# A Mixture-of-Experts stage whose small matmuls are padded to 128 x 128

**Trace summary.** One profiled execution on the slowest core, in us unless ns is written; L12 is line 12 of the kernel. 1 busy time (PEld: TensorE's weight loads), 2 busy tenths in 40 slices (PEclk: granted clock), 3 DMA queues, 4 the chain that ended last, 5 costly groups with the idle time before them and its releaser, 6 DMA issues.

```text
span 837.6 us, 13305 instructions
## 1 busy us (share of the span) xinstructions
PE 798.4 (95%) x4712; PEld 570.7 (68%) x4712; DVE 566.8 (68%) x1354; ACT 517.4 (62%) x938; POOL 187.3 (22%) x204
## 2 busy tenths in 40 slices
PE   5599999999999999999999999999998999999996
PEld 2366667777777777777677777667766676666664
DVE  4455776576477557648756764876597878898874
ACT  2377686677757757776876767687355544444442
POOL 1000100010010001001001100012144457766665
PEclk9699999999999999999999999999999999999998
DMA  4806005004201500420140044000000000000000
GB/s 128 254 4 148 1 20 134 1 1 100 65 1 27 127 1 4 102 51 26 34 118 2 1 103 125 1 14 1 13 1 1 1 25 26 26 0 26 14 14 25
DMA packets 19714, 36.97 MB, mean 44 GB/s; under 512 B 3040, under 2 KB 3616, under 8 KB 19520
## 3 DMA queue, kind: packets, MB, share of 16 engines
q1 hardware_dynamic: 19648, 36.12, 16.6%
HBM read 8.85 MB, written 2.10 MB: 13 GB/s over the span
## 4 chain that ended last, share of the span: by engine, by line
PE 81%; DVE 11%; issue 3%; ACT 3%; DMA 1%; POOL 1%; SPq 0%; POOLq 0%; DVEq 0%; ACTq 0%
PE ob L321 15%; PE tb L310 15%; PE sc L299 13%; PE sc L441 8%; PE mcb L375 7%; PE mcb L369 5%; PE mcb L357 4%; PE mab L341 3%; DVE pt L899 2%; PE mab L345 1%; PE tb L466 1%; PE ob L479 1%; PE ob L482 1%; PE ob L480 1%; DVE score L838 1%
## 5 line engine op out<-in xcount | busy, mean ns | idle before, releaser
L700 DVE TENSOR_REDUCE nmax<-sc 128x1 f32<-128x1024 f32 x128 | 156.6, 1224 | 135.5 <-PE sc L299 135.0
L538 ACT COPY pt<-tb 128x512 f32<-128x512 f32 x256 | 151.1, 590 | 142.7 <-PE tb L310 142.0
L310 PE MATMUL tb<-ident,prob 128*128 128x128 f32 x1024 | 161.0, 280 | 5.1 <-ACT pt L538 4.2
L299 PE MATMUL sc<-kst,qst 128*128 128x512 f32 x512 | 152.4, 420 | 9.4 <-DMA qst<-parts 9.4
L310 PEld LDWEIGHTS tb<-ident,prob 128*128 128x128 f32 x1024 | 115.8, 141 | 60.5 <-issue 37.8
L545 ACT ACTIVATE prob<-sc,nmax 128x1024 f32<-128x1024 f32 x128 | 145.0, 1132 | 8.5 <-DVE nmax L700 8.5
L321 PE MATMUL ob<-pt,v 128*64 128x256 f32 x1024 | 138.1, 391 | 1.2 <-ACT att L551 0.4
L1139 POOL TENSOR_SCALAR ve<-mv 128x4 f32<-128x4 f32 x48 | 15.1, 314 | 524.1 <-DVE mv L710 340.9
L299 PEld LDWEIGHTS sc<-kst,qst 128*128 128x128 f32 x512 | 88.4, 193 | 21.1 <-DMA qst<-parts 9.6
L321 PEld LDWEIGHTS ob<-pt,v 128*64 128x64 f32 x1024 | 62.9, 136 | 41.0 <-issue 22.5
L441 PE MATMUL sc<-kst,qst 128*128 128x512 f32 x256 | 86.8, 420 | 0.0
(11 more groups left out here) (139 smaller groups left out, 1109.7 us busy)
## 6 DMA issues: line engine op xcount, KB each, us to landing
qst<-parts SPq DMA_DIRECT2D x64, 256.0 KB, 4.2
kst<-parts SPq DMA_DIRECT2D x64, 128.0 KB, 2.3
xn<-x_in SPq DMA_DIRECT2D x8, 256.0 KB, 2.9
out<-pt SPq DMA_DIRECT2D x8, 256.0 KB, 2.0
x<-x_in SPq DMA_DIRECT2D x3, 512.0 KB, 6.2
cw<-c_w SPq DMA_DIRECT2D x2, 515.0 KB, 5.2
tab<-tables SPq DMA_DIRECT2D x1, 1024.0 KB, 6.8
tab<-moe_w SPq DMA_DIRECT2D x2, 512.0 KB, 5.5
```

The lines of the kernel that those rows point to most:

```text
L299: last = nc.tensor.matmul(sc[h][:, kh * HALF:(kh + 1) * HALF], qst[par][h][:, low, qt * P:(qt + 1) * P], kst[par][h][:, kh * HALF:(kh + 1) ...
L310: last = nc.tensor.transpose(tb[:, i * P:(i + 1) * P], prob[h][:, kt * P:(kt + 1) * P], ident[:])
L538: nc.scalar.copy(pt[q % 2][:, h, 4 * fill:4 * fill + 4, (qt % 2) * P:(qt % 2 + 1) * P], tb[:].rearrange("p (k c) -> p k c", c=P)).then_inc ...
L700: nc.vector.tensor_reduce(nmax[:, u % 4:u % 4 + 1], sc[h][:], AX.X, ALU.max, negate=True).then_inc(max_done, 1)
```

**Starting point.**

- median of 3 runs: 841.14 us (838.16 to 842.43)
- span of the profiled execution: 837.6 us
- TensorE matmul busy: 798.4 us, 95% of the span
- VectorE busy: 566.8 us, 68%
- ScalarE busy: 517.4 us, 62%
- GpSimd busy: 187.3 us, 22%
- TensorE in the chain that ended last: 81%
- combine matmul's share of that chain (L466, bank tb): 1%

**Reference program.**

```python
# MoE: xt is (4096, 128), 16 experts of inner width 64, top 4
scores = sigmoid(xt @ gate_w.T)
_, idx = top_k(scores + gate_b, 4)
w = take_along_axis(scores, idx); w = 2.5 * w / sum(w)
comb = zeros((T, 16)).at[arange(T)[:, None], idx].add(w)
for e in range(16):                       # a scan
    gate, up = split(xt @ w13[e].T, 2)
    y = y + comb[:, e, None] * ((silu(gate) * up) @ w2[e].T)
gate, up = split(xt @ w13_s.T, 2)         # the shared expert, inner width 64
y = y + (silu(gate) * up) @ w2_s.T
x = layernorm(x + y)
```

**Modification.** The combine's operands get 128 rows in place of 32; the added ones are zero. `cat` is 128 columns wide, zeroed once past the first 32, so its transpose writes 128 rows. The shared expert's gate and up weights are padded to 128 columns each, and its down weights to 128 rows. The vector, scalar and GpSimd operations on its products then cover 128 partitions.

```diff
-        w13 = [tab[:, i, :] for i in range(2)] + [sb("w13s", [P, 2 * INTER])]
+        w13 = [tab[:, i, :] for i in range(2)] + [sb("w13s", [P, 2 * P])]
-        w2s = sb("w2s", [INTER, D])
+        w2s = sb("w2s", [P, D])
-        sel = sb("sel", [2 * EXPERTS, PAIRS, P], F32R)
+        sel = sb("sel", [P, PAIRS, P], F32R)
-        cat = sb("cat", [P, HT, 2 * EXPERTS], F32R)
-        combt = [sb(f"combt{i}", [2 * EXPERTS, MT], F32R) for i in range(2)]
+        cat = sb("cat", [P, HT, P], F32R)
+        combt = [sb(f"combt{i}", [P, MT], F32R) for i in range(2)]
...
+                    if g == 0:
+                        pe.wait_ge(cat_zeroed, 1)
                     pe.wait_ge(cat_done, g + 1)
                     pe.wait_ge(m_read, 3 * g + 2)
                     for t in range(HT):
-                        last = nc.tensor.transpose(mbank[0:2 * EXPERTS, t * P:(t + 1) * P], cat[:, t, :].bitcast(F32), ident[:])
+                        last = nc.tensor.transpose(mbank[:, t * P:(t + 1) * P], cat[:, t, :].bitcast(F32), ident[:])
...
-                rows = P if p < PAIRS else INTER
-                cols = slice(col * rows, (col + 1) * rows)
+                cols = slice(col * P, (col + 1) * P)
                 for w, xs, first, end in ((whi, xhi, True, False), (wlo, xhi, False, False), (whi, xlo, False, True)):
-                    last = nc.tensor.matmul(bank[0:rows], w[p][:, cols], xs[par], start=first, stop=end)
+                    last = nc.tensor.matmul(bank[:], w[p][:, cols], xs[par], start=first, stop=end)
...
-                nc.tensor.matmul(ybank[:], hi, hxhi[s][0:rows], start=p == 0, stop=False)
-                nc.tensor.matmul(ybank[:], lo, hxhi[s][0:rows], start=False, stop=False)
+                nc.tensor.matmul(ybank[:], hi, hxhi[s], start=p == 0, stop=False)
+                nc.tensor.matmul(ybank[:], lo, hxhi[s], start=False, stop=False)
                 pe.wait_ge(hxlo_done, e + 1)
-                nc.tensor.matmul(ybank[:], hi, hxlo[s][0:rows], start=False, stop=p == PAIRS).then_inc(down_done, 1)
+                nc.tensor.matmul(ybank[:], hi, hxlo[s], start=False, stop=p == PAIRS).then_inc(down_done, 1)
...
-                    nc.scalar.copy(combt[par][:], mbank[0:2 * EXPERTS, :]).then_inc(m_read, 1)
+                    nc.scalar.copy(combt[par][:], mbank[:]).then_inc(m_read, 1)
...
             nc.vector.memset(epsneg[:], -0.5).then_inc(consts_set, 1)
+            nc.vector.memset(cat[:, :, 2 * EXPERTS:].bitcast(F32), 0.0).then_inc(cat_zeroed, 1)
```

More of the change, by code:

```diff
@@ L114, in program @@
         act2 = sb("act2", [P, CHUNKS, HALF])
-        w13 = [tab[:, i, :] for i in range(2)] + [sb("w13s", [P, 2 * INTER])]
+        w13 = [tab[:, i, :] for i in range(2)] + [sb("w13s", [P, 2 * P])]
         w2e = sb("w2e", [P, PAIRS, D])
-        w2s = sb("w2s", [INTER, D])
+        w2s = sb("w2s", [P, D])
         gwt, gb = sb("gwt", [P, EXPERTS]), sb("gb", [P, EXPERTS])
         iota = sb("iota", [P, EXPERTS])
-        sel = sb("sel", [2 * EXPERTS, PAIRS, P], F32R)
-        self32 = act2[0:2 * EXPERTS, 0:2, :].rearrange("p a (b c) -> p (a b) c", c=P)
+        sel = sb("sel", [P, PAIRS, P], F32R)
+        self32 = act2[:, 0:2, :].rearrange("p a (b c) -> p (a b) c", c=P)
         xin = [xn1[:, i * HT:(i + 1) * HT, :] for i in range(2)]
@@ L142, in program @@
         whi, wlo = ([*(qst[0][i][:, k, j * 2 * P:(j + 1) * 2 * P] for i in range(2) for j in range(PAIRS // 2)),
-                     kst[0][k][:, 0:2 * INTER]] for k in range(2))
-        w2shi, w2slo = (kst[0][k][0:INTER, 2 * P:3 * P] for k in range(2))
+                     kst[0][k][:, 0:2 * P]] for k in range(2))
+        w2shi, w2slo = (kst[0][k][:, 2 * P:3 * P] for k in range(2))
         xhi = [kst[0][i][:, HALF:SEQ] for i in range(2)]
@@ L181, in program @@
         gate_step, route_step, cat_done = sem("gate_step"), sem("route_step"), sem("cat_done")
+        cat_zeroed = sem("cat_zeroed")
         whi_done, split_done, xhi_done, xlo_done = sem("whi_done"), sem("split_done"), sem("xhi_done"), sem("xlo_done")
@@ L653, in gate_silu @@
                 e, s = STAGES * g + p, (par + p) % 2
-                rows = P if p < PAIRS else INTER
                 act.wait_ge(g_filled, e + 1)
                 after(act, gu_done, e - 1)
-                nc.scalar.activation(sg[s][0:rows], gbank[s][0:rows], ACT.Silu).then_inc(sg_done, 1)
+                nc.scalar.activation(sg[s], gbank[s], ACT.Silu).then_inc(sg_done, 1)
             def hx_high(e):
                 g, p, s = e // STAGES, e % STAGES, e % 3
-                rows = P if p < PAIRS else INTER
                 if p < PAIRS:
@@ L667, in hx_high @@
                 after(act, down_done, e - 2)
-                nc.scalar.copy(hxhi[s][0:rows], hx[s][0:rows]).then_inc(hxhi_done, 1)
+                nc.scalar.copy(hxhi[s], hx[s]).then_inc(hxhi_done, 1)
             def sum_out(g):
@@ L891, in up_mul @@
                     after(dve, hxlo_done, e - 2)
-                nc.vector.tensor_tensor(dst[0:rows], ubank[s][0:rows], sg[s][0:rows], ALU.mult).then_inc(gu_done, 1)
+                nc.vector.tensor_tensor(dst, ubank[s], sg[s], ALU.mult).then_inc(gu_done, 1)
             def weigh(g, par, p):
@@ L901, in hx_low @@
             def hx_low(e):
-                s, rows = e % 3, P if e % STAGES < PAIRS else INTER
+                s = e % 3
                 dve.wait_ge(hxhi_done, e + 1)
                 dve.wait_ge(hxlo_done, e)
-                nc.vector.tensor_tensor(hxlo[s][0:rows], hx[s][0:rows], hxhi[s][0:rows].bitcast(F32), ALU.subtract).then_inc(hxlo_done, 1)
+                nc.vector.tensor_tensor(hxlo[s], hx[s], hxhi[s].bitcast(F32), ALU.subtract).then_inc(hxlo_done, 1)
             def finish(g, par, part):
@@ L985, in _ @@
             W13_PARTS = [(qst[0][0][:, 0], qst[0][0][:, 1]), (qst[0][1][:, 0], qst[0][1][:, 1]),
-                         (kst[0][0][:, 0:2 * INTER], kst[0][1][:, 0:2 * INTER])]
+                         (kst[0][0][:, 0:2 * P], kst[0][1][:, 0:2 * P])]
             def split_w13(i):
@@ L1176, in hx_low @@
             def hx_low(e):
-                s, rows = e % 3, P if e % STAGES < PAIRS else INTER
+                s = e % 3
                 pool.wait_ge(hxhi_done, e + 1)
-                nc.gpsimd.tensor_tensor(hxlo[s][0:rows], hx[s][0:rows], hxhi[s][0:rows].bitcast(F32), ALU.subtract).then_inc(hxlo_done, 1)
+                nc.gpsimd.tensor_tensor(hxlo[s], hx[s], hxhi[s].bitcast(F32), ALU.subtract).then_inc(hxlo_done, 1)
             def scale_b1(layer):
@@ L1256 @@
     w13 = ff["w13"].reshape(PAIRS, 2, 2, INTER, D).transpose(4, 0, 2, 1, 3).reshape(D, 2 * PAIRS * P)
-    w13 = np.concatenate([w13, ff["w13_s"].T], axis=1)
+    w13 = np.concatenate([w13, np.pad(ff["w13_s"].reshape(2, INTER, D), ((0, 0), (0, P - INTER), (0, 0))).reshape(2 * P, D).T], axis=1)
     w2e = ff["w2"].reshape(PAIRS, 2, D, INTER).transpose(1, 3, 0, 2).reshape(2 * INTER, PAIRS, D)
@@ L1263 @@
         "x_in": at["x"], "a_w": a_w, "wo_w": at["wo"], "c_w": c_w, "tables": rotary_tables(),
-        "ident_in": np.eye(P, dtype=np.float32), "sel_in": sel.reshape(2 * EXPERTS, PAIRS, P),
+        "ident_in": np.eye(P, dtype=np.float32), "sel_in": np.pad(sel.reshape(2 * EXPERTS, PAIRS, P), ((0, P - 2 * EXPERTS), (0, 0), (0, 0))),
         "iota_in": np.broadcast_to(np.arange(EXPERTS, dtype=np.float32), (P, EXPERTS)),
-        "moe_w13": w13, "moe_w2": w2e, "moe_w2s": ff["w2_s"].T, "gate_wt": ff["gate_w"].T,
+        "moe_w13": w13, "moe_w2": w2e, "moe_w2s": np.pad(ff["w2_s"].T, ((0, P - INTER), (0, 0))), "gate_wt": ff["gate_w"].T,
         "gate_b": np.broadcast_to(ff["gate_b"], (P, EXPERTS)),
```

**Effect.** Change in run time: -1.4%.

The changed kernel took 827.98 us (median of 4 runs, 826.39 to 828.48), against 839.81 us for the kernel before on the same chip: a ratio of 0.9857, 95% interval 0.9834 to 0.988, or 12 us less. Ratios are given as put on record; they differ by up to 0.3% from the quotient of the two medians beside them. The profiled execution has a span of 826.7 us, 10.9 us under the 837.6 us of before.

What follows compares the result with a forecast made beforehand. TensorE and VectorE both run close to full in a middle tile, VectorE setting the pace in half of it. Five middle tiles at 1.5 and three others at about 2 save 13.5 us: 828 us, between 822 and 836.

Steps and rivals of the forecast that it cites:

- What one combine costs: Around each 32-row combine matmul in the MoE stage: 0.10 + 0.19 = 0.29 us beyond two ordinary steps, 2.3 us a tile.
- What one middle tile gives: Five middle MoE tiles: some 1.5 us saved in each, 7.5 us together; VectorE's 23.93 us caps any tile's saving at 2.8.
- one half of a tile: Middle tile, 710.38 to 724.71: VectorE has no idle time and sets the pace, so a faster TensorE only waits longer.
- the other half: Rest of a middle tile, about 13 us with five stages: the saving counts there, some 1.5 us a tile.
- The first two tiles and the last, at 2 us each: MoE tiles where VectorE has room: about 2 us saved in each, 6 us together.
- The slower outcome: 128 driven rows lower the granted clock; at 0.95 the MoE stage loses about 10 us against 5 gained: 846 us, chance 0.04.

**Why the total was right and its parts were not.**

The main cause of the outcome, 827.98 us after 839.81 us, is as forecast: matmuls whose row count differs from their neighbours' hold TensorE up, and padding them to 128 rows ends that. With the combine alone padded the kernel took 832.03 us against 838.05 us, a ratio of 0.9901; the whole change has 0.9857. With each 32-row combine issued twice the second cost one ordinary step of 0.23 us, so the short matmul is not slow, the change of rows is. A second cause was not foreseen: padding the shared expert also widened one VectorE operation, and that alone, with every matmul left as it was, gave a ratio of 0.9967 (835.95 us against 838.03 us). In the traces the eight tiles of the MoE stage took 11.1 us less with the whole change, 8.1 us less with the combine alone padded and 3.5 us less with that one operation widened. So somewhat over two thirds of the gain come from the row changes. The forecast of 828 us was met, but its terms were far off in opposite directions.

**What one combine costs.** The prediction took the delay of the combine (0.10 us) and of the next projection (0.19 us), 0.29 us in all. It stopped one step too early. In the kernel before, the down matmul starts at 699.84 us and the third projection after the combine at 701.16 us, 1.32 us later; after the change the same stretch takes 0.92 us (693.96 to 694.88). The price is 0.40 us a combine. It is spread as if each change of row count delayed the two matmuls behind it by 0.10 us each, and a combine has two changes. The weight loads of the kernel before show what goes with it:

```profile
699.61 0.19 PEld L482 LDWEIGHTS ob<-qst 128*128 128x128 f32 x1
700.16 0.18 PEld L466 LDWEIGHTS mcb<-combt,sel 32*128 32x128 f32 x1 [0.36 <-issue]
```

The combine's load starts with its matmul (700.16 and 700.17), while the load of the 128-row matmul ahead of it starts a step earlier (699.61 for 699.84). That this late load is what delays the matmul is argued and not shown by a run. The Trainium skill ("TensorEngine Tiling (Array Packing)", Key Properties) states that changing the tiling mode drains TensorE. The trace agrees for rows, with 0.20 us a change. For columns it shows no such cost: the shared expert's 64-column projections are followed by a 128-column matmul after the usual 0.23 us (719.99 to 720.22).

**What one middle tile gives.** The prediction put TensorE's saving at 2.4 to 2.6 us a tile; its busy time fell by 2.9 us, from 26.25 to 23.36 us. The prediction said that VectorE sets the pace in one half of a tile, so that this half gives nothing, and that the other half gives 1.5 us. The first part held in the main: VectorE has no wait in that half before or after, and it took 14.33 us before and 13.98 us after. The second failed: three middle tiles gave 0.65 us each over both halves, so that the other half gave 0.30 us, and a fourth tile gave 0.24 in all. The failing step is that the saving counts in the half where VectorE had waits. There VectorE takes 3.07 us in one go to normalise the next x, and the sum that frees a PSUM bank stands behind it in its queue; TensorE now waits 1.12 us for that sum, and in the other half 1.64 us (0.52 before) for `cat`, the combine weights that the routing puts out last. VectorE also waits 0.65 us for GpSimd's standard deviations ahead of the normalisation, but that is not what costs the time: with the combine alone padded it waited 0.20 us for them, and TensorE still waited 0.66 us and the tile took 26.05 us. With part of VectorE's statistics, normalisation and routing cut away from tile 3 on, the kernel before kept its pace (839.05 us, 26.83 us a tile), and the changed one went to 824.24 us with every other tile at 24.90 us: VectorE still waited 0.61 us for GpSimd, but took 1.31 us to normalise, and TensorE's wait of 1.12 us had gone. The one for `cat` (1.70 us) had not, as the routing's last steps were not cut. So of TensorE's 2.9 us a tile, 2.2 come back as waits for VectorE; shorter work on VectorE took the first of the two waits away, and what would take away the second was not tried.

**The first two tiles and the last, at 2 us each.** Counting tiles from 0, tile 0 gave 0.14 us, as TensorE waited more. The last (7) gave 3.07 us: TensorE's busy time fell by 3.09 us there (25.17 to 22.08), and its waits stayed as they were (7.89 and 7.91 us), as VectorE has no next tile to prepare. Tile 1 gave 4.59 us, and most of that is no saving of TensorE. With VectorE's product in the shared expert's stage made 128 partitions wide and nothing else changed, tile 1 fell from 39.03 to 35.46 us. In the kernel before, a small addition on GpSimd beside that product took 1.17 us instead of 0.23; VectorE's normalisation started late and took longer (1.25 us of wait, 3.08 us instead of 2.07); TensorE waited 2.32 us for the combine's bank and then ran 5.17 us at a mean granted clock of 0.67. The padding ended this by the way. It was not foreseen, and it is why padding the shared expert alone gave a ratio of 0.994 where its row changes, 0.17 us in a middle tile, come to about 1.4 us in eight tiles. Its size is less sure than its cause, as the clock behind the wait varied: with the long addition in place tile 1 took 39.03, 41.76 and 38.41 us in three executions, at clocks of 0.96, 0.88 and 1.00, the last in a kernel that issued each combine twice.

**The slower outcome.** That 128 rows would lower the granted clock did not happen: its mean over the profiled execution is 0.987 before and after. The prediction set a loss of 10 us against a gain of 5 there and gave no reason for the 5; with its own gain of 13.5 us that case would still have come out faster. The clock fell to 0.94 in one middle tile after the change. It did so behind TensorE's wait of 1.65 us for `cat`, as in the kernel with VectorE's work cut, where the projections step by 0.43 us in place of 0.23 after such a wait. But the same wait stands ahead of three more tiles of the changed kernel, the two middle ones of which kept clock 1.00, and what decides between them stays open.

That the time came out at 828 us is in part luck. In the traces the five middle tiles gave 3.3 us where 7.5 were forecast, and the other three 7.8 us where 6 were: 11.1 us in place of 13.5. And the prediction started from a median of 841.14 us, which one more run of the kernel before brought to 839.81 us. The gain between the medians is 11.8 us. The sizes of the terms earned less trust than the total suggests.

**What to carry to other kernels.**

Look in the timeline at the starts of matmuls around one whose row count differs; follow them until the steps are even again, and count every late one. Zero rows up to the neighbours' count cost nothing on TensorE here and took 0.40 us per odd matmul off it; 0.65 of 2.9 us a middle tile reached the kernel's time. Before adding this up, find what TensorE will wait for next, by the order of work on the other engines and not only by their busy share: here VectorE was busy 23.9 of 26.1 us and had waits of its own, and still one operation of 3.07 us on it held TensorE up.

**What was not expected of the hardware.**

- The count of partitions of one VectorE operation changed how long a neighbouring GpSimd operation took, at the same distance in time: 1.17 us beside the 64-partition product, 0.23 us beside the 128-partition one. All four profiles with the narrow product show the long one, all four with the wide product the short one. At the borders between middle tiles another GpSimd operation, part of the last layer norm, stands beside the same product. It took 1.80 us with the narrow product and 0.80 us with the wide one, again in four kernels each, there without effect on the tile's length (26.77 and 26.79 us). The long one ends (627.64) just after VectorE's next operation, a sum of two operands from SBUF (626.87 for 0.67 us). Where no such sum follows, at the border to the last tile (803.12), the layer norm's operation took 0.80 us beside the narrow product too. The Trainium skill ("SBUF — State Buffer", Who interferes with whom) states that a VectorE operation with two SBUF inputs and a GpSimd operation that reads SBUF exclude each other, and that issue order decides which of them waits. The trace agrees with the first part, in that the long operation needs the sum and ends behind it. It does not show the second: by the recorded starts (626.47 and 626.87) the GpSimd operation was first and ended last. Why the width of the product decides this stays open.
- The same small GpSimd delay of 0.94 us cost 3.6 us of a tile between two executions, through two waits (2.0 us) and the clock (1.6 us).
- A wait of 1.70 us on TensorE was followed by nearly 4 us at a granted clock of 0.57 (716.92 to 720.89) in every other middle tile of the changed kernel with VectorE's work cut, and by no lower clock in the tiles between.
